# Order of the short attention products within a head's turn on TensorE, with matching order on ScalarE and VectorE

## What was changed

In the loop's turns TensorE now does P's transposes of half 0, then the scores of half 0; after that the first part of `outs` and query steps; then P's transposes of half 1, the values of half 0 and the scores of half 1 in one row; then the second part of `outs` and query steps 3 and 4 (first head only); then the values of half 1. ScalarE and VectorE take their items in a new order. Pair 0 keeps its order, in a function of its own. No work is added or removed.

```diff
@@ -1336,20 +1336,27 @@
                     if start:
                         normalised(0, 1, 1)
                     exps(i + j, 1 - j, 0)
-                    ot1_evac(i, j, 0, par)
-                    if j == 0:
-                        q_copy(i + 1)
-                    exps(i + j, 1 - j, 1)
-                    pt1_evac(i, j, 1)
-                    normalised(i + j, 1 - j, 0)
                     if start:
+                        ot1_evac(i, j, 0, par)
+                        exps(i + j, 1 - j, 1)
+                        pt1_evac(i, j, 1)
+                        normalised(i + j, 1 - j, 0)
                         fill_store(FILL_MAIN + 1)
 
                         act.wait_ge(fill_mm, FILLS)
-                    if start or j == 0:
                         o_highs(i, par)
+                    else:
+                        if j == 0:
+                            q_copy(i + 1)
+                        normalised(i + j, 1 - j, 0)
+                        if j == 0:
+                            o_highs(i, par)
                     if j == 1 and l1_items(i, 1):
                         q_highs(i + 2, par)
+                    if not start:
+                        pt1_evac(i, j, 1)
+                        ot1_evac(i, j, 0, par)
+                        exps(i + j, 1 - j, 1)
                     normalised(i + j, 1 - j, 1)
                     ot1_evac(i, j, 1, par)
                     if j == 1 and l1_items(i, 1):
@@ -1926,20 +1933,28 @@
 
 
                     sums(i + j, 1 - j, 0)
+                    if start:
+                        sums(1, 0, 1)
+                        ot1_lo(0, 1, 0, 0)
+                        inverse(1, 0, 0)
+                        pair_sums(1, 5)
+                        late_fill(FILL_MAIN + 1)
+                        pair_sums(1, 6)
+                        inverse(1, 0, 1)
+                        ot1_lo(0, 1, 1, 0)
+                        continue
                     adds(0)
-                    sums(i + j, 1 - j, 1)
-                    ot1_lo(i, j, 0, par)
                     inverse(i + j, 1 - j, 0)
                     for s in (5, 6) if j else (1, 2):
                         pair_sums(i + 1, s)
-                        if start and s == 5:
-                            late_fill(FILL_MAIN + 1)
+                    ot1_lo(i, j, 0, par)
+                    sums(i + j, 1 - j, 1)
+                    adds(1)
                     inverse(i + j, 1 - j, 1)
-                    adds(1)
-                    ot1_lo(i, j, 1, par)
                     if j == 0:
                         pair_sums(i + 1, 3)
                         pair_sums(i + 1, 4)
+                    ot1_lo(i, j, 1, par)
             pairs(dve, pair)
 
             def last_out(b):
@@ -2348,35 +2363,44 @@
                     pe.wait_ge(x1_ready, u + NB - 1)
                     product(pe, bank[:, 6 + b % 2, :], out_terms(0, par, b) + out_terms(1, par, b)).then_inc(o1_mm, 1)
 
+            def first_pair():
+
+                for j in range(2):
+                    scores(j, 1 - j, 0)
+                    p_transposes(0, j, 0)
+                    if j == 0:
+                        queries(1, 1, 2)
+                    scores(j, 1 - j, 1)
+                    values(0, j, 0)
+                    for s in (5,) if j else (3, 4):
+                        queries(1, 1, s)
+                    if j == 1:
+                        fill(FILL_MAIN + 1)
+                    p_transposes(0, j, 1)
+                    if j == 0:
+                        fill(FILL_MAIN)
+                    if j == 1:
+                        queries(1, 1, 6)
+                    values(0, j, 1)
+                pe.wait_ge(fill_out, FILLS)
+
             def pair(i, par):
-                start = isinstance(i, int) and i == 0
+                if isinstance(i, int) and i == 0:
+                    return first_pair()
                 for j in range(2):
 
-                    first = start and j == 0
+                    p_transposes(i, j, 0)
                     scores(i + j, 1 - j, 0)
-                    p_transposes(i, j, 0)
-                    if not start:
-                        outs(i - 1, 1 - par, j, 0)
-                    if first:
-                        queries(1, 1, 2)
+                    outs(i - 1, 1 - par, j, 0)
+                    for s in (5, 6) if j else (0, 1, 2):
+                        queries(i + 1, 1 - par, s)
+                    p_transposes(i, j, 1)
+                    values(i, j, 0)
                     scores(i + j, 1 - j, 1)
-                    values(i, j, 0)
-                    for s in (5,) if j else (3, 4) if first else (0, 1, 2):
+                    outs(i - 1, 1 - par, j, 1)
+                    for s in () if j else (3, 4):
                         queries(i + 1, 1 - par, s)
-                    if start and j == 1:
-                        fill(FILL_MAIN + 1)
-                    p_transposes(i, j, 1)
-                    if j == 1:
-                        queries(i + 1, 1 - par, 6)
-                    if not start:
-                        outs(i - 1, 1 - par, j, 1)
-                    if first:
-                        fill(FILL_MAIN)
                     values(i, j, 1)
-                    if start and j == 1:
-                        pe.wait_ge(fill_out, FILLS)
-                    for s in () if j or first else (3, 4):
-                        queries(i + 1, 1 - par, s)
             pairs(pe, pair)
 
             def part_before(b):
```

## The program it belongs to

```python
def _L1_xattn_ref(hidden_states, key_value_states, attention_mask, position_bias, ln_weight, w_q, w_k, w_v, w_out):
    x = _rmsnorm(hidden_states, ln_weight)
    h_q = (x @ w_q.T).reshape(b, lq, H, DH)
    h_k = (key_value_states @ w_k.T).reshape(b, lk, H, DH)
    h_v = (key_value_states @ w_v.T).reshape(b, lk, H, DH)
    score = jnp.einsum('bqhd,bkhd->bhqk', h_q, h_k) + position_bias[None]
    score = softmax(where(mask, score, -inf))
    attn = jnp.einsum('bhqk,bkhd->bqhd', score, h_v).reshape(b, lq, H * DH)
    return hidden_states + attn @ w_out.T
```

## Where the time went without the edit

| | |
|---|---|
| time, median of 3 runs | 1680.8 us (1680.2 to 1682.73) |
| the profiled execution: its time / its span | 1680.19 / 1678.0 us |
| TensorE busy over the span | 98% |
| VectorE / ScalarE / GpSimd busy over the span | 73% / 47% / 46% |
| TensorE's share of the chain that ended last | 86% |
| granted TensorE clock, mean | 0.999 |
| stretch 1103 to 1133 us: TensorE / VectorE / ScalarE busy | 30.00 / 21.29 / 19.26 us |
| one pair, from a scores start at 1103.34 to the same one at 1132.88 | 29.54 us |
| twelve wide matmuls behind P's transposes (1109.58 to 1112.43) | 2.85 us |
| twelve wide matmuls behind values (1113.24 to 1116.06) | 2.82 us |
| wide matmuls in an undisturbed row (1479.15 to 1481.87, twelve) | 2.72 us |
| one exponential of 128x128 (L1244), four to a half | 391 ns |
| `q_copy` on ScalarE (L1207) | 0.60 us |

### Its profile

The page is one execution under the profiler, slowest core; times in us unless marked ns, Lnnn a source line. Parts: engine busy times, 40 slices in busy tenths (PEclk is TensorE's granted clock), DMA queues, the critical chain, the costliest instruction groups (busy, mean ns, idle before and its releaser), DMA issues.

```text
span 1678.0 us, 27711 instructions
## 1 busy us (share of the span) xinstructions
PE 1642.6 (98%) x8424; PEld 1379.3 (82%) x8424; DVE 1229.0 (73%) x2225; ACT 794.8 (47%) x2118; POOL 769.5 (46%) x622
## 2 busy tenths in 40 slices
PE   7999999999999999999999999999999999999998
PEld 6788888887888888888888777888888888878886
DVE  6889667668778788788793576776767767687775
ACT  3333222425445544445455366666666666642221
POOL 4555444445455445454462384544555454322220
PEclk9999999999999999999999999999999999999999
DMA  4465555533102102112022243323232332323231
GB/s 139 156 199 193 191 194 163 151 113 107 62 15 75 44 31 69 44 38 69 13 76 70 69 129 105 120 99 117 98 130 105 119 116 85 123 77 113 88 100 51
DMA packets 121897, 169.98 MB, mean 101 GB/s; under 512 B 9440, under 2 KB 62944, under 8 KB 121824
## 3 DMA queue, kind: packets, MB, share of 16 engines
q1 hardware_dynamic: 112480, 164.66, 29.9%
q10 hardware_dynamic: 9344, 4.40, 0.9%
HBM read 124.99 MB, written 44.04 MB: 101 GB/s over the span
## 4 chain that ended last, share of the span: by engine, by line
PE 86%; DVE 5%; POOL 3%; issue 2%; ACT 1%; DMA 1%; SPq 0%; DVEq 0%; ACTq 0%; POOLq 0%
PE bank L325 24%; PE bank L327 24%; PE bank L326 23%; PE bank L353 5%; PE bank L2082 3%; PE bank L2337 3%; PE bank L2293 3%; DVE w_o L317 1%; POOL wop L453 1%; DMA raw<-l_k_dram 1%; DVE raw L1466 0%; DVE q_t L1508 0%; POOL w_v L317 0%; DVE sm L1524 0%; POOL ws L917 0%
## 5 line engine op out<-in xcount | busy, mean ns | idle before, releaser
L325 PE MATMUL bank<-w_o,o_t 128*128 128x512 f32 x512 | 211.7, 414 | 2.5 <-POOL w_o L317 2.0
L453 POOL TENSOR_TENSOR wop<-raw,wop 128x1024 fp32r<-128x1024 f32 x60 | 146.3, 2448 | 138.6 <-ACT wop L1000 138.6
L327 PE MATMUL bank<-w_o,o_t 128*128 128x512 f32 x512 | 201.9, 394 | 0.0
L326 PE MATMUL bank<-w_o,o_t 128*128 128x512 f32 x512 | 200.5, 392 | 0.0
L1244 ACT ACTIVATE p<-sm,nmx 128x128 f32<-128x128 f32 x256 | 99.8, 391 | 112.0 <-PE bank L353 57.8
L812 POOL TENSOR_TENSOR q_sq<-q_raw 128x512 f32<-128x512 f32 x64 | 71.3, 1114 | 164.7 <-ACT q_raw L1013 164.7
L1080 ACT ACTIVATE p_t<-bank 128x512 fp32r<-128x512 f32 x64 | 38.3, 599 | 200.5 <-PE bank L353 200.5
L1000 ACT ACTIVATE wop<-raw 128x1024 fp32r<-128x1024 f32 x62 | 64.7, 1058 | 130.2 <-PE bank L327 127.0
L325 PE MATMUL bank<-wop,cb 128*128 128x512 f32 x280 | 112.1, 400 | 11.6 <-DVE wop L1512 5.7
L926 POOL TENSOR_TENSOR bm<-m,b_sb 128x512 f32<-128x512 f32 x64 | 81.9, 1290 | 88.2 <-DMA b_sb<-bias_dram 56.9
L325 PE MATMUL bank<-cb,xn_t 128*128 (+1 forms) x288 | 118.7, 412 | 0.0
(11 more groups left out here) (270 smaller groups left out, 4750.3 us busy)
## 6 DMA issues: line engine op xcount, KB each, us to landing
v_d<-stg SPq DMA_DIRECT2D x64, 256.0 KB, 2.6
k_d<-stg SPq DMA_DIRECT2D x64, 256.0 KB, 2.2
raw<-l_q_dram SPq DMA_DIRECT2D x64, 256.0 KB, 2.9
raw<-l_o_dram SPq DMA_DIRECT2D x64, 256.0 KB, 3.4
k_t<-k_d SPq DMA_DIRECT2D x32, 512.0 KB, 4.6
v<-v_d SPq DMA_DIRECT2D x32, 512.0 KB, 3.2
raw<-l_k_dram SPq DMA_DIRECT2D x19, 512.0 KB, 4.3
pk<-f_p_dram SPq DMA_DIRECT2D x33, 256.0 KB, 3.4
```

The lines of the kernel that those rows point to most:

```text
L325: pe.matmul(dst, lh, rh, start=(first and k == 0), stop=False)
L326: pe.matmul(dst, lh, rl, start=False, stop=False)
L327: last = pe.matmul(dst, ll, rh, start=False, stop=(final and k == n - 1))
L453: eng.tensor_tensor(wop[:, g % RING, 1], w_operand(g // STEPS, g % STEPS), wop[:, g % RING, 0].bitcast(F32), ALU.subtract).then_inc(op_low, 1)
```

## Forecast, written ahead of the run

The prediction took TensorE, busy for all 30 us of a pair, as the bound. Waits of 6 us less some 2.3 us saved made it nearly 4 us slower: 1684.5 us, range 1675.5 to 1691.

## Measured

| | before | changed |
|---|---|---|
| time, median (lowest to highest), four runs each | 1680.5 us (1679.95 to 1682.73) | 1694.5 us (1692.89 to 1696.28) |
| the profiled execution: its time / its span | 1680.19 / 1678.0 us | 1692.89 / 1690.9 us |
| TensorE's share of the chain that ended last | 86% | 77% |
| one pair of the loop, scores start to scores start | 29.55 us | 30.34 us |

What follows compares the result with a forecast made beforehand.

Steps and rivals of the forecast that it cites:

- only matmul spacing and new waits could move the time: In the second attention's loop, TensorE is busy for all 30 us of a pair, so only these two count.
- The chain named: ScalarE and VectorE, second head's turn into next pair: half-1 normalisation, values' eviction, sums, exponentials, bank 0 copy; 8.1 us after last values start.
- The wait that the longer chain brings: TensorE before query step 2: chain 8.1 us against TensorE's 7.8; wait 0.3 to 0.8 us a pair, 6 us at 0.45.
- The saving by denser short products: TensorE's rows of P, scores and values: fewer hand-overs into wide matmuls save 0.16 us a pair, some 2.3 us over 14 pairs.
- The sum as a whole: Whole kernel: 6 us of waits against some 2.3 us saved, net nearly 4 us slower; slower by over 0.2% had chance 0.40.
- The best case: Chain shorter, no wait, saving alone: 1678 us, or 1675 with P before short work at 0.36; faster by over 0.2%: 0.25.

## Review

### Why the prediction had the direction right and the size wrong

**The main cause.** Once in each of 13 pairs TensorE waits 0.7 us for ScalarE's copy that frees bank 0 for query step 2. In the second head's turn, the softmax of half 1 ends too late on ScalarE, and everything that the next pair needs stands behind it. In the kernel before, the half-1 exponentials of that turn start 3.87 us ahead of the last values of the pair (1124.02 against 1127.89):

```profile
1124.02 0.40 ACT L1244 ACTIVATE p<-sm,nmx 128x128 f32<-128x128 f32 x1 [1.24 <-PE bank L353]
```

The pair's last values and the start of the next query step 2, on TensorE in the kernel before:

```profile
1127.89 1.05 PE L2337 MATMUL bank<-p_t,v 128*128 128x128 f32 x8
...
1137.40 0.39 PE L325 MATMUL bank<-xs,ws 128*128 128x512 f32 x1
```

In the changed kernel these exponentials start 0.12 us ahead of the last values (1131.65 against 1131.77), because on VectorE their sums come after the query sums and the low part of the values. That reason is read from the orders in the trace; no run moved the sums alone. Their scores now come later too, but that does not decide it: with TensorE's old order put back, and the other two engines as changed, they started 1.05 us behind the last values. The normalisation, 0.17 us after the start of the values before, comes 2.02 us after it. Then normalisation, eviction of the values, low part, sums, exponentials and the copy that frees bank 0 follow one another, TensorE resumes 8.42 us after the start of the values, and it would need the bank after 7.71. TensorE's new order has a part in this: before, step 2 started 9.51 us after the values (1137.40, above), 1.8 us later than it is now wanted, and a copy as late as this one would not have held it up. With nothing changed but that the eviction of the values stands ahead of that normalisation, the kernel took 1682.58 us in place of 1694.5, and TensorE's 7.9 us of waits for the copy were gone. So it is shown that the late chain is the cause: of the 14.0 us over the kernel before, 2.5 stayed (the kernel before took 1680.06 us in that session).

**Where the time is.** The profiled executions' spans differ by 12.9 us. By starts in the traces, the first loop pair takes 36.80 us in place of 34.14 (2.7 us); the twelve after it lose 0.79 us each, one of them 0.70 more, with a wait of 1.24 us (10.2 us together); the last loop pair, which waits as well, and the code behind it nearly balance. A wait of 0.8 us in each pair against a loss of 0.79 leaves nothing for any saving.

**Point by point.**

- That only matmul spacing and new waits could move the time, as TensorE was busy throughout: right. The loss is made of TensorE's waits and the restarts behind them.
- The chain named, from the half-1 normalisation to the copy: right link by link. From the normalisation to the first exponential the changed kernel takes 4.22 us, where 4.21 had been read from the rows; exponentials, copy and hand-over take 2.18, where 2.16 was said.
- The wait that the longer chain brings, put at 0.3 to 0.8 us a pair and entered in the sum at 0.45, or 6 us: this step failed, by its size. The normalisation was placed 1.7 us after the start of the values and came at 2.02; TensorE got there at 7.71 us, not 7.8; and the restart behind a wait costs another 0.1. The stated upper end, 0.8 us, is what every pair paid: near 11 us in place of 6. A difference of two chains of 8 us was taken as if its middle were known to 0.1 us.
- The first loop pair was left out of the sum. It alone lost 2.7 us: its weights come from GpSimd at nearly the same time in every order, and the scores and values that used to stand in front of query step 0 no longer fill the time. With TensorE's old order and all else changed, this wait was 1.0 us and the pair took 34.19 us, as before; with the new order the wait was 3.4 to 3.5 us. So the loss comes with TensorE's new order. How much of it is the wait itself was read from traces only, as the granted clock differs between these kernels in this pair.
- The saving by denser short products, put at 0.16 us a pair or 2.3 us: four times too large. With no wait in the loop a pair took 29.51 us against 29.55. P ahead of short work does cost 0.43 us, near the estimated 0.44 (1132.66 to 1133.09), but the wide matmuls behind scores lose more than those behind values (twelve took 2.86 us from 1128.91 to 1131.77, against 2.82), and the new order ends all four rows of a pair in them.
- The sum as a whole: 6 us of waits less 2.3 us of saving gave nearly 4 us slower. The terms came out at about 11 us of waits, 2.7 us for the first loop pair and 0.5 us of saving. The best case, 1675 us with P before short work at 0.36 us, is 1 us off by its own numbers: 0.08 us more for four P in 14 pairs gives 4.5 us below 1678.5, or 1674.

**What fell on the way.** It was held that with TensorE's old order the new orders of the other engines cost nothing. With that order put back alone the kernel took 1688.8 us, not 1680.5: the values of half 0 then wait 0.6 us a pair for P's eviction. And moving the copy alone ahead of the exponentials gave 1689.89 us, since the low part of the query weights, behind the same normalisation, was late next, in nine pairs, by 0.3 to 1.3 us.

ScalarE takes its items in program order throughout: bank 0's product was done at about 1138.3, and the copy ran at 1139.57, as soon as the exponentials ahead of it had ended. This is the rule of the Trainium skill, TensorE: Matmul & The Clock Gate, section "Architectural detail: the array is 16× 32×32, not 1× 128×128", that the queues of ScalarE and VectorE are strictly first in, first out; the trace agrees. The Trainium skill, Perfetto Trace Analysis, section "Optimization Strategy", says that the same gap repeating on the engine that should be saturated can mean too few buffers for the next tile. Here the gap repeats at 0.55 to 0.57 us in twelve of thirteen pairs, and it is a buffer that comes free late; but it closed without another buffer, by the order of the engine that frees it.

### What to carry to other kernels

When work is regrouped on a saturated engine, write down for each buffer when the regrouped engine will want it and when the other engines' orders will have freed it, and compare the two sums. Where they lie within half a microsecond, the whole range of the wait stays open (here its upper end came), and the first turn of the loop has to be counted apart. Items that free a bank or feed the next turn belong ahead of items that nothing waits for soon: evicting before normalising gave back 12 of the 14 us here, though the kernel stayed 2.5 us slower than before. A wait that moves to another buffer when its own item is moved points to a common item further up the chain.

### What the runs showed of the hardware

- Inside a row of short products nothing is cheaper. Eight records cost 0.88 to 0.89 us and P's four 0.43 to 0.44 before another short product, and 0.81 to 0.82 and 0.35 to 0.36 before a wide one, but the twelve wide ones behind then lose 0.09 to 0.14 us. Four rows in place of seven per pair were worth 0.04 us in 29.5.
- A stop of TensorE costs more than its length: behind a wait of 0.71 us, six wide matmuls took 1.49 us instead of 1.36 to 1.39. Behind the 3.44 us wait of the first loop pair the granted clock was 0.60 on average from 1045 to 1049 us, partly at the lower of the two levels (1.2 of 2.4 GHz). The kernel before has the like, 0.57 from 1039 to 1043 us, behind a wait of 1.96 us for `w_o`, so the change moved this stretch and did not add it. The wait before it does not settle the clock: with TensorE's old order and the rest as changed, the same wait for `w_o` took 1.97 us, and the granted clock stayed at 1.00 from 1038 to 1058 us. The twelve matmuls behind the wait took 2.85 us there, and 4.44 us in each of the two slow stretches, which are these:

```profile
1039.00:1043.00 4.00, 4.00 (x11) 0.57 0.36 118
```

```profile
1045.00:1049.00 4.00, 4.00 (x12) 0.60 0.66 212
```

The columns are the stretch, its length, TensorE's busy time, matmul records, granted clock, DMA share and GB/s; the first line is before, the second after.
